# Expert biases: from matmuls on TensorE to broadcast rows in the weight ring, added by VectorE

## The diff under test

The three biases of an expert are broadcast over 128 partitions into the ring behind its weights: three more transfers for each expert, 512 KB together. The bias matmuls, the split and its trip through DRAM go. VectorE adds the gate and up bias to PSUM into `g_sum` and `u_sum` and then clips; the activations of tile `j` come first in its stage, and the output rows of tile `j - 1`, which ScalarE made before, second. ScalarE makes `b_share`, the down bias times the row's weight. TensorE waits for one more drained output than before.

```diff
-        EW = MC * 2 * F + (F // 128) * DM
+        BW = MC * 2 * F + (F // 128) * DM
+        EW = BW + 2 * F + DM
...
 # SyncE, load_expert
+                for src, at, width in ((b_gate, 0, F), (b_up, F, F), (b_down, 2 * F, DM)):
+                    sp.dma_start(w_ring[:, buf, BW + at:BW + at + width],
+                                 src[ds(e, 1), :].rearrange("o n -> (o n)").partition_broadcast(128))\
+                      .then_inc(w_loaded, 16)
+                sp.wait_ge(w_loaded, 96 * (e + 1))
...
 # GpSimd, ahead of the gathers
-            pool.tensor_copy(b_part[:, 0, :], b_nat[:]).then_inc(bias_step, 1)
...
-            pool.tensor_copy(b_part[:, 2, :], b_rest[:]).then_inc(bias_step, 1)
...
 # ScalarE, stage
                 if has[0]:
+                    e, w = where(act, j)
+                    act.wait_ge(w_loaded, 96 * e + 96)
+                    wait_for(act, o_drained, j - 1)
+                    act.activation(b_share[:, r, :], wr[:, ds(w + BW + 2 * F, DM)], ACT.Copy,
+                                   scale=x_tile[:, i % XB, ds(e + DM, 1)]).then_inc(share_ready, 1)
                     act.wait_ge(g_ready, j + 1)
                     act.activation(sig[:, r, :], g_min[:, r, :], ACT.Sigmoid, scale=1.702).then_inc(sig_ready, 1)
-                if has[1]:
-                    e = act.value_load(tile_tab[0:1, 0, ds(j - 1, 1)], min_val=0, max_val=E - 1)
-                    act.wait_ge(o_full, j + 1)
-                    wait_for(act, added, 16 * (j - 2))
-                    act.activation(o_tile[:, 1 - r, :], ps_o[1 - r][:], ACT.Copy, scale=x_tile[:, (i - 1) % XB, ds(e + DM, 1)])\
-                       .then_inc(o_drained, 1)
...
 # VectorE
+            def activate(j, r):
+                _, w = where(dve, j)
                 dve.wait_ge(gu_full, j + 1)
-                dve.tensor_scalar(g_min[:, r, :], ps_gu[:, r, 0:F], 7.0, None, ALU.min).then_inc(g_ready, 1)
-                dve.tensor_scalar(u_min[:, r, :], ps_gu[:, r, F:2 * F], 1.0, 8.0, ALU.add, ALU.min)\
+                dve.tensor_tensor(g_sum[:, r, :], ps_gu[:, r, 0:F], wr[:, ds(w + BW, F)], ALU.add).then_inc(g_added, 1)
+                dve.tensor_tensor(u_sum[:, r, :], ps_gu[:, r, F:2 * F], wr[:, ds(w + BW + F, F)], ALU.add)\
                    .then_inc(gu_drained, 1)
+                dve.wait_ge(g_added, j + 1)
+                dve.tensor_scalar(g_min[:, r, :], g_sum[:, r, :], 7.0, None, ALU.min).then_inc(g_ready, 1)
+                dve.wait_ge(gu_drained, j + 1)
+                dve.tensor_scalar(u_min[:, r, :], u_sum[:, r, :], 1.0, 8.0, ALU.add, ALU.min).then_inc(u_ready, 1)
                 dve.wait_ge(sig_ready, j + 1)
...
+            def stage(j, i, has):
+                r = i % 2
+                if has[0]:
+                    activate(j, r)
+                if has[1]:
+                    e, _ = where(dve, j - 1)
+                    dve.wait_ge(o_full, j + 1)
+                    dve.wait_ge(share_ready, j)
+                    wait_for(dve, added, 16 * (j - 2))
+                    dve.scalar_tensor_tensor(o_tile[:, 1 - r, :], ps_o[1 - r][:],
+                                             x_tile[:, (i - 1) % XB, ds(e + DM, 1)], b_share[:, 1 - r, :],
+                                             ALU.mult, ALU.add).then_inc(o_drained, 1)
...
 # TensorE, stage
-                    mm(ps_gu[:, r, :], ones3[:], br[:, ds(e * (2 * F + DM), 2 * F)], start=True, stop=False)
                     for c in range(MC):
                         last = mm(ps_gu[:, r, :], xT_tile[:, r, c, :], wr[:, ds(w + c * 2 * F, 2 * F)],
-                                  start=False, stop=(c == MC - 1))
+                                  start=(c == 0), stop=(c == MC - 1))
...
-                    wait_for(pe, o_drained, j - 2)
-                    mm(ps_o[1 - r][:], ones3[:], br[:, ds(eb * (2 * F + DM) + 2 * F, DM)], start=True, stop=False)
+                    wait_for(pe, o_drained, j - 1)
```

More of the change, by code:

```diff
@@ L87, in keep @@
             return outer.enter_context(nc.sbuf_tensor(name, shape, dt))
-        bias_dram = nc.dram_tensor("bias_parts", (E, 3, 2 * F + DM), bf16, kind="Internal").ap()
         amax_dram = nc.dram_tensor("amax_rows", (3, 128, 2), fp32, kind="Internal").ap()
@@ L196, in flamingo_block @@
         w_ring = sm("w_ring", [128, NB, EW])
-        b_rows = sm("b_rows", [3, E, 2 * F + DM], bf16)
-        ones3 = sm("ones3", [3, 128], bf16)
         t_end_i = sm("t_end_i", [SQ, E], i32)
@@ L208, in sr @@
             return routing.enter_context(nc.sbuf_tensor(name, shape, dt))
-        b_nat = sr("b_nat", [E, 2 * F + DM])
-        b_rest = sr("b_rest", [E, 2 * F + DM])
-        b_part = sr("b_part", [E, 3, 2 * F + DM], bf16)
         iota_e_i = sr("iota_e_i", [128, E], i32)
@@ L259, in flamingo_block @@
         pad_far = sr("pad_far", [128, NT])
-        routing.close()
         def st(name, shape, dt=fp32):
@@ L267, in flamingo_block @@
         xT_tile = st("xT_tile", [128, 2, MC, 128])
+        g_sum = st("g_sum", [128, 2, F])
+        u_sum = st("u_sum", [128, 2, F])
         g_min = st("g_min", [128, 2, F])
@@ L273, in flamingo_block @@
         hidT = st("hidT", [128, 2, FC, 128])
+        b_share = st("b_share", [128, 2, DM])
         o_tile = st("o_tile", [128, 2, DM])
         tiles.close()
+        routing.close()
         moe.close()
@@ L360, in flamingo_block @@
         moe_floats = sem("moe_floats")
[L361 to L364, removed]
         gathers_ready = sem("gathers_ready")
@@ L376, in flamingo_block @@
         gu_full = sem("gu_full")
+        g_added = sem("g_added")
+        gu_drained = sem("gu_drained")
         g_ready = sem("g_ready")
-        gu_drained = sem("gu_drained")
+        u_ready = sem("u_ready")
+        share_ready = sem("share_ready")
         sig_ready = sem("sig_ready")
@@ L470, in flamingo_block, with where @@
         block = outer.enter_context(nc.Block())
+        wr = w_ring[:].rearrange("p b w -> p (b w)")
+        def where(eng, j):
+            return (eng.value_load(tile_tab[0:1, 0, ds(j, 1)], min_val=0, max_val=E - 1),
+                    eng.value_load(tile_tab[0:1, 1, ds(j, 1)], min_val=0, max_val=(NB - 1) * EW))
         def expert_tiles(eng, stage):
@@ L578, in _ @@
             attention_stored(sp)
-            for part, src in ((slice(0, F), b_gate), (slice(F, 2 * F), b_up), (slice(2 * F, 2 * F + DM), b_down)):
-                sp.dma_start(b_nat[:, part], src).then_inc(bias_loaded, 16)
             def load_expert(e, buf):
@@ L588, in load_expert @@
                   .then_inc(w_loaded, 16)
-                sp.dma_start(w_ring[:, buf, MC * 2 * F:EW].rearrange("p (c n) -> p c n", c=FC),
+                sp.dma_start(w_ring[:, buf, MC * 2 * F:BW].rearrange("p (c n) -> p c n", c=FC),
                              w_down[ds(e, 1), :, :].rearrange("o (c p) n -> p (o c) n", p=128)).then_inc(w_loaded, 16)
-                sp.wait_ge(w_loaded, 48 * (e + 1))
+                for src, at, width in ((b_gate, 0, F), (b_up, F, F), (b_down, 2 * F, DM)):
[3 more added lines that the diff above has]
+                sp.wait_ge(w_loaded, 96 * (e + 1))
                 sp.sem_inc(sp_turns, 1)
@@ L596, in _ @@
                 load_expert(e, e)
[L597 to L601, removed]
             sp.sem_inc(o_full, 1)
@@ L702, in _ @@
             pool.memset(ones_eb[:], 1.0).then_inc(moe_consts, 1)
-            pool.memset(ones3[:], 1.0).then_inc(moe_consts, 1)
-            pool.wait_ge(moe_consts, 8)
+            pool.wait_ge(moe_consts, 7)
             pool.affine_select(out=before[:], in_=before[:], compare_op=ALU.is_gt, fill=0.0, base=0,
@@ L718, in _ @@
                 .then_inc(weights_stored, 16)
-            pool.wait_ge(bias_loaded, 48)
-            pool.tensor_copy(b_part[:, 0, :], b_nat[:]).then_inc(bias_step, 1)
[L722 to L728, removed]
-            pool.tensor_copy(b_part[:, 2, :], b_rest[:]).then_inc(bias_step, 1)
             pool.wait_ge(gathers_ready, 1)
@@ L758, in _ @@
             pool.wait_ge(weights_stored, 16)
-            pool.wait_ge(bias_stored, 16)
             for j in range(AHEAD):
@@ L1229, in _ @@
                                    top_value[:, :, 0:1].broadcast_to([SQ, B, TOPK]), ALU.subtract))
-            dve.wait_ge(moe_consts, 9)
+            dve.wait_ge(moe_consts, 8)
             dve.tensor_copy(iota_e[:], iota_e_i[:]).then_inc(moe_floats, 1)
@@ L1311, in stage @@
                 dve.wait_ge(glu_ready, j + 1)
-                dve.wait_ge(gu_drained, j + 1)
+                dve.wait_ge(u_ready, j + 1)
                 dve.scalar_tensor_tensor(hid[:, r, :], u_min[:, r, :], -6.0, glu[:, r, :], ALU.max, ALU.mult)\
                    .then_inc(hid_ready, 1)
+            def stage(j, i, has):
[10 more added lines that the diff above has]
+                                             ALU.mult, ALU.add).then_inc(o_drained, 1)
             expert_tiles(dve, stage)
@@ L1575, in transpose_tile @@
                 last.then_inc(xT_full, 1)
```

(16 more changed lines are left out.)

## The program it belongs to

```python
x = x + jnp.tanh(g_xattn[0]) * _L0_xattn_ref(_layernorm(x, axis=-1), ctx_1024, ...)
...
logits = x @ gate_w.T + gate_b
topk_logits, topk_idx = jax.lax.top_k(logits, K)              # K = 4
topk_weight = jax.nn.softmax(topk_logits, axis=-1)
...
gate = jax.lax.ragged_dot(xt, w_gate, group_sizes) + b_gate[gid]   # 512 -> 256
up = jax.lax.ragged_dot(xt, w_up, group_sizes) + b_up[gid]         # 512 -> 256
gate = jnp.minimum(gate, 7.0)
up = jnp.clip(up, -7.0, 7.0)
glu = gate * jax.nn.sigmoid(1.702 * gate)
activated = (up + 1.0) * glu
outs = jax.lax.ragged_dot(activated, w_down, group_sizes) + b_down[gid]   # 256 -> 512
...
y = jnp.sum(outs * topk_weight[..., None], axis=1)
```

## Baseline

| what | value |
|---|---|
| time, median of 3 runs (lowest, highest) | 3711.59 us (3710.74, 3715.36) |
| the profiled execution: its time, its span | 3715.66 us, 3713.7 us |
| mean granted TensorE clock | 0.975 |
| first matmul of the expert stage (line 1595) | 2778.03 us |
| last one of line 1619 starts | 3699.11 us |
| TensorE, share of the span that it is busy | 92% |
| VectorE, ScalarE, GpSimd | 50%, 43%, 39% |
| line 1595 of a tile and of the next one | 3403.06, 3409.89 us |
| transposes of hid start, next tile | 3406.91 us |
| reloads of an expert in the expert stage | 28, at 2800.3 to 3396.2 us |

### Its profile

How to read it: one execution, slowest core, us unless ns; L and a number is a source line. 1 busy time by engine, 2 the same in 40 slices (tenths; PEclk the granted TensorE clock), 3 DMA queues, 4 the chain that set the end, 5 groups by cost and what they waited for, 6 DMA issues and landing times.

```text
span 3713.7 us, 65201 instructions
## 1 busy us (share of the span) xinstructions
PE 3430.0 (92%) x21016; PEld 2131.5 (57%) x21017; DVE 1868.6 (50%) x3576; ACT 1588.2 (43%) x3366; POOL 1434.4 (39%) x1336
## 2 busy tenths in 40 slices
PE   2799999999999999999999999999479999999998
PEld 1466666666666666666666666676244444444443
DVE  4656565565655656565565655656582222222222
ACT  2455455554545545555454555555103222222222
POOL 1234334343443434334343343433314444444444
PEclk9799999999999999999999999999779999999999
DMA  4000000000000000000100010000024565665441
GB/s 153 14 21 13 18 15 25 18 17 18 13 18 26 14 20 13 18 22 17 22 13 18 13 26 18 17 13 12 25 70 101 117 162 139 168 153 121 77 73 30
DMA packets 115716, 172.91 MB, mean 47 GB/s; under 512 B 18065, under 2 KB 66815, under 8 KB 115507
## 3 DMA queue, kind: packets, MB, share of 16 engines
q1 hardware_dynamic: 79203, 93.41, 9.3%
q0 software_dynamic: 30000, 63.66, 9.3%
q10 hardware_dynamic: 6304, 12.58, 0.9%
HBM read 129.61 MB, written 48.35 MB: 48 GB/s over the span
## 4 chain that ended last, share of the span: by engine, by line
PE 81%; DVE 6%; issue 3%; DMA 3%; POOL 2%; ACT 1%; SPq 0%; POOLq 0%; DVEq 0%; ACTq 0%
PE ps_k L1402 13%; PE ps_s L1597 11%; PE ps_a L1346 11%; PE ps_a L1454 9%; PE ps_w L1432 8%; PE ps_a L1371 7%; PE ps_s L1446 7%; PE ps_a L1545 4%; PE ps_k L1619 3%; PE ps_w L1619 3%; PE ps_a L1498 2%; PE ps_w L1566 2%; DMA out<-o_tile,scatter_now 1%; POOL rk L673 1%; PE ps_s L1595 1%
## 5 line engine op out<-in xcount | busy, mean ns | idle before, releaser
L660 POOL TENSOR_TENSOR probs<-probs,p_inv 100x722 f32<-100x722 f32 x256 | 355.0, 1389 | 785.8 <-DVE p_inv L1097 785.8
L1402 PE MATMUL ps_k<-wk_sb,ctxT 128*128 128x512 f16 x2304 | 597.1, 387 | 0.0
L854 ACT ACTIVATE probs<-ps_s,s_bias,rq 100x361 f32<-100x361 f32 x512 | 332.5, 652 | 393.5 <-DVE s_bias L1090 392.6
L1597 PE MATMUL ps_s<-w_ring,xT_tile 128*128 x1056 | 491.6, 608 | 0.0
L1454 PE MATMUL ps_a<-pT,ctx 128*128 128x400 f16 (+1 forms) x2304 | 412.2, 332 | 37.7 <-DVE ctxT L1016 37.7
L1432 PE MATMUL ps_w<-wo_sb,oT 128*100 128x512 f16 x1536 | 376.2, 381 | 1.2 <-DVE oT L1107 1.2
L1101 DVE SCALAR_TENSOR_TENSOR pT<-ps_a,pT 128x400 f16<-128x400 f32 (+1 forms) x384 | 207.4, 568 | 335.4 <-ACT pT L864 335.4
L751 POOL DMA_INDIRECT out<-o_tile,scatter_now x132 | 211.1, 1599 | 409.7 <-issue 274.6
L1446 PE MATMUL ps_s<-kT,qT 128*100 128x361 f32 x1024 | 356.9, 470 | 3.4 <-ACT probs L854 3.4
L670 POOL TENSOR_SCALAR k_se<-k_ss,epsk 128x12 f32<-128x12 f32 x128 | 41.1, 321 | 814.2 <-DVE k_ss L1131 695.7
L1306 DVE TENSOR_SCALAR g_min<-ps_s 128x256 f32<-128x256 f32 x132 | 56.0, 424 | 592.8 <-PE ps_s L1597 592.8
(11 more groups left out here) (212 smaller groups left out, 5213.1 us busy)
## 6 DMA issues: line engine op xcount, KB each, us to landing
w_ring<-in_L_ffn_w_gate SPq DMA_DIRECT2D x32, 512.0 KB, 4.5
w_ring<-in_L_ffn_w_up SPq DMA_DIRECT2D x32, 512.0 KB, 5.6
w_ring<-in_L_ffn_w_down SPq DMA_DIRECT2D x32, 512.0 KB, 6.6
ctx_whole<-in_ctx SPq DMA_DIRECT2D x32, 256.0 KB, 2.8
x_in<-in_x SPq DMA_DIRECT2D x32, 200.0 KB
x1xn<-in_x SPq DMA_DIRECT2D x32, 200.0 KB
out<-x1xn SPq DMA_DIRECT2D x32, 200.0 KB
xn_rows<-x1xn SPq DMA_DIRECT2D x32, 200.0 KB
```

The costliest lines, as they stand in the source:

```text
L660: pool.tensor_tensor(pr, pr, p_inv[:, parity, 2 * hp:2 * hp + 2].unsqueeze(2) .broadcast_to([SQ, 2, SK]), ALU.mult).then_inc(probs_ready, 1)
L854: act.activation(probs[:, (l - lag) % 2, h, :], ps_s[0:SQ, j, 0:SK], ACT.Exp, bias=s_bias[:, hp, j:j + 1], scale=rq[:, g, h, r:r + 1], acc ...
L1402: last = mm(ps_k[:, t, :], ctxT16[:, slot, CC * xp + c, 128 * t:128 * t + 128], wk16[:, l % NG, c, W_HALF[wp], :], start=(c == 0 and (xp, ...
L1597: last = mm(ps_gu[:, r, :], xT_tile[:, r, c, :], wr[:, ds(w + c * 2 * F, 2 * F)], start=False, stop=(c == MC - 1))
```

## Timing with the edit

The kernel now needs 2.0% more time.

The changed kernel takes 3787.11 us (median of 4 runs, 3784.58 to 3788.90) against 3713.48 us for the kernel before in the same comparison (4 runs, 3710.74 to 3718.63): a ratio of 1.0196, 95% interval 1.0181 to 1.0211, or 73.6 us. The forecast was 3658 us, in 3622 to 3705. The profiled execution of the changed kernel has a span of 3786.7 us and a mean granted TensorE clock of 0.964.

A forecast was written before the change was run, and what follows sets the result against it. The prediction took TensorE to set the pace in the expert stage, with the loop of scatters close behind. Its sum was 3711.6 - 82 + 35 - 5 = about 3660 us; predicted 3658 us, 3622 to 3705.

The forecast's parts named there:

- TensorE sets the pace; removing two bias matmuls gives 0.62 us a tile, 82 us.: Expert stage: TensorE is busy without a gap; two bias matmuls fewer per tile save 0.62 us x 132 tiles, 82 us.
- What is added goes to engines with room: Expert stage: VectorE and ScalarE idle for most of a tile, so the added work fits there; no term in the sum.
- hid's delay fits: Expert stage: hid comes about 0.8 to 1.6 us later, but is done 4.2 us before TensorE wants it.
- the output row behind it, on VectorE, fits too: Expert stage: the output row moves to VectorE behind the activations, with room in a 6.3 us tile.
- Broadcasts lengthen the disturbed scatters, 28 to 42 us.: Expert reloads: three broadcasts, 512 KB more per expert, lengthen disturbed scatters; 1 to 1.5 us lost per reload, 28 reloads.
- The 5.79 us that stood for an undisturbed scatter: Scatters in the expert stage: 5.79 us from start to start undisturbed, 8.31 us while other transfers are under way.
- The forecast's slower case, 112 us lost to broadcasts: Expert reloads: stretched scatters block VectorE and the activations, 4 us per reload, 112 against 82 us, time 3740 us; slower 0.13.
- A few us from dropping the bias split at the start.: Kernel start: removing the bias split from GpSimd and its trip through memory is worth a few us at most.

## Review

### Why the prediction was wrong

The main cause: the change puts the output row of the tile before behind the activation of the present one, and the gather of a later tile waits, through GpSimd, for that row. The row is done 6.00 us after the transposes of the gathered rows start, where it was done after 3.80 us (medians over all tiles 6.20 and 3.73 us), and TensorE's wait for gathered rows goes from 2.8 to 129.0 us in the profiled executions. Eight kernels were profiled: the kernel before, the same without its bias matmuls, the changed kernel, and five edits of the changed one. In the seven without bias matmuls the span less that wait comes to 3652 to 3660 us, against 3711 us for the kernel before: the change lost as much as that wait is longer than the 50 to 60 us by which the rest became shorter. With VectorE's output row moved ahead of the two products and nothing else, the kernel took 3731 us instead of 3787; with the bias broadcasts also left out of the reloads, that one order is worth 102 us (3679 against 3781). The broadcasts are the second cause: left out alone they save 6 us, but 52 us once the row is early.

- **TensorE sets the pace; removing two bias matmuls gives 0.62 us a tile, 82 us.** That TensorE paced the kernel before holds, but the term is mis-sized. Removed by themselves the matmuls gave 40 us (3674 against 3715). Most tiles go from 6.83 to 6.30 us, but one in four only from 7.26 to about 6.95; four tiles in a row go from 27.76 to 26.07 us in the median, 0.42 us a tile, or 55 us over 131 tiles. The gain lies at the gate and up matmuls. At the down matmuls there was nothing to be had, since their bias matmul filled time in which ScalarE copies hid; without it they start as late as before, 1.06 us after the transposes of hid against 1.07, now behind a recorded wait for that copy. The chain of waits of the kernel before had that bias matmul in it, with 0.32 us, yet taking it out moved nothing there. The remaining difference of 55 to 40 is nearly all the wait for gathers, which rose from 2.8 to 15.6 us.
- **What is added goes to engines with room; hid's delay fits; the output row behind it, on VectorE, fits too.** The step that failed, and the sum held no term for it. For hid it was right: hid is done at 3605.85 and wanted at 3607.94 in the changed kernel, and all of TensorE's waits for it come to 1.2 us. For the output row the question was put wrongly. Its reader is not TensorE but GpSimd, which issues a scatter and then the gather of the tile four ahead; and that gather also waits for the row itself, as the row reads its weight from the buffer that the gather refills. Idle time of VectorE says nothing of that; the distance from the transposes to the finished row does, since the gather closes a loop over two tiles. A turn of it without any reload took 13.45 us, where TensorE without the bias matmuls needs about 13.0 us for two tiles. That order is the place is shown from three sides, each with one order changed: the bias share behind the sigmoid took 47 us off the changed kernel, the output row ahead of the products 56 us, the gather ahead of the scatter 64 us.
- **Broadcasts lengthen the disturbed scatters, 28 to 42 us.** As the change stands, leaving the broadcasts out of the reloads saves 6 us (3781 against 3787), hardly clear of the noise, because the late output row already holds everything up. Once the row is early, the same edit saves 52 us (3679 against 3731): beside a reload two scatters came 10.8 us apart with the broadcasts and 7.7 us without them, and of 131 such distances 25 were above 9 us with them and 4 without. So the mechanism was there, and larger than named, but hidden behind a longer wait. The 5.79 us that stood for an undisturbed scatter had a reload issued within it, at 3036.41 us; away from reloads 5.80 us was measured, so the figure holds. The forecast's slower case, 112 us lost to broadcasts, named this mechanism, which by itself is worth 6 us here, and not the output row's place. The Trainium skill, "DMA: Bandwidth & Descriptors", section "Issuing engines are not separate DMA queues", says that transfers started by different engines run on the same 16 DMA engines and interleave; the trace agrees, as SyncE's broadcasts put GpSimd's scatters further apart, 10.8 us against 7.7.
- **A few us from dropping the bias split at the start.** Right: from the routing's first comparison to the first matmul of the first expert tile it took 116.8 us before and 112.4 us after.

One way through the sum, from run to run: 40 us gained by taking the bias matmuls out of the kernel before; 5 us lost from there to the change with the row early and no broadcasts in the reloads (3679 against 3674); 102 us lost to the order; 6 us to the broadcasts: 73 us. Each step starts where the one before ends, so that they add up to the measured difference is no check of them. The 5 us are within the noise, and they are what is left of a larger cost: that kernel starts its expert stage 8 us sooner and spends 12 us more in it (895 against 883), 7 us of them in the wait for gathers. The last two shares hang on the order in which they are taken, as the 6 and the 52 us show; only their sum is fixed.

Left open: how the loss divides between the bias share, the register loads ahead of it and ahead of the output row, and the row's place as such. The register loads were not moved by themselves. Why the kernels with the change also reach the routing 2 to 8 us sooner was not tested.

### What to carry to other kernels

Before moving an operation to an engine with room, ask who waits for its result and which buffer that frees: here an output row, far from TensorE's next input in the code, released the scatter that stood ahead of the gather of that input, and the buffer that this gather fills. Measure the whole loop against the tiles that it spans, rather than the idle time of the engine. And a matmul that a chain of waits names is worth only what is not waited for in its place once it is gone.

### What the runs showed of the hardware

Addresses from a table take time on the chain of the loop. In the changed kernel's chain ScalarE's register work between the copy of the gathered rows and the bias share runs from 3439.59 to 3441.06 us, VectorE's between hid and the output row from 3442.70 to 3444.35 us: together 3.1 us in a turn of 17.25 us. What moving them away would give back is not shown.

In one stretch a wait was also followed by a slower TensorE. In the kernel with the output row ahead of the products it waited 2.46 us for gathered rows; the four down matmuls then took 3.57 us instead of 1.88, at a granted clock of 0.54, near the lower of its two levels, 1.2 of 2.4 GHz:

```profile
3339.80 0.66 PE L1343 MATMUL ps_a<-ident,x_tile 128*128 128x128 f32 x4 [2.46 <-DMA x_tile<-xn_rows,gather_now]
3340.29 3.57 PE L1606 MATMUL ps_w<-w_ring,hidT 128*128 x4
```

The stretches around it (start and end us, length; busy time with instructions; granted clock; DMA share; GB/s):

```profile
3329.00:3337.00 8.00, 7.11 (x22) 1.00 1.01 287
3337.00:3340.20 3.20, 0.73 (x7) 1.00 0.35 121
3340.20:3343.90 3.70, 3.70 (x8) 0.54 0.46 54
3343.90:3347.30 3.40, 3.40 (x10) 1.00 0.80 159
```

The Trainium skill, "TensorE: Matmul & The Clock Gate", section "HAM oscillation — how this bites in real kernels", says that waits for transfers between short groups of matmuls throw TensorE back to its slow clock; this stretch agrees. It explains no more than a small part of the loss here: from the first expert matmul on, the time less the wait for gathered rows is 868 us in the kernel before without its bias matmuls, where that wait is 15.6 us, and 880 us in the changed kernel, where it is 129.0 us.
